# Polynomial attention of one layer, reworked: pairs of tiles, projections in split passes, scores in 32-row tiles of the PE array

## What was changed

Layer 0 gets a function of its own, `polynomial_attention`; layer 1 keeps the old one. A step now handles a pair of tiles (16 pairs). The weights and the normalised, transposed input are split into high and low float32r parts, and all three projections become three passes of float32r matmuls, 256 columns each, instead of float32 ones. GpSimd no longer spreads the queries. Instead, each score matmul uses 32 rows of the array, which hold two heads; the queries are copied twice from PSUM, each copy scaled by a column (`in_pair`) that holds the factor of the queries in the rows of one of the two heads and zero in the others. Four such matmuls, on four different groups of 32 rows, write four PSUM banks. ScalarE makes the high parts and VectorE the low parts, both straight from PSUM. The remaining work (squares, mask, attended values, output projection) is the same, in a new order.

```diff
@@ -559,6 +559,325 @@
             tile_steps(pe, step, lag=3, peel=6)
+def polynomial_attention(nc, c, X, d):
...
+        wqkv2 = ph.sb("wqkv2", [P, 2, KC, 3 * E], F32R)
...
+        xT = ph.sb("xT", [P, 2, KC, 2 * P], F32R)
+        k2 = ph.sb("k2", [P, 2, 2, KC, 2, P], F32R)
+        q2 = ph.sb("q2", [P, 2, 2, KC, 2, 2, P], F32R)
+        v = ph.sb("v", [P, 2, 2, H, D1])
+        square = ph.sb("square", [P, 2, 4, P])
+        w = ph.sb("w", [P, 4, 4, P])
...
+        ps_s = [ph.ps(f"s{j}") for j in range(4)]
+        ps_o = [ph.ps(f"o{i}") for i in range(2)]
+        ps_a, ps_b = ph.ps("a"), ph.ps("b")
...
+            def step(s, par):
+                if live(s, NP):
+                    wait_apart(pool, var_ready, s + 1, c.passed_pool)
+                    nc.gpsimd.tensor_scalar(rstd[:, par, 0, :], mv[:, par, :, 1], LN_EPS, None,
+                                            ALU.add).then_inc(eps_added, 1)
+                    pool.wait_ge(eps_added, s + 1)
+                    nc.gpsimd.tensor_tensor(rstd[:, par, 1, :], rstd[:, par, 0, :],
+                                            c.minus_half[:, 0:1].to_broadcast([P, 2]), ALU.pow)\
+                        .then_inc(rstd_ready, 1)
+            tile_steps(pool, step, n=NP, lag=0)
+        @block.vector
+        def _(dve):
+            def normalised_heads(t, i):
+                dve.wait_ge(pv_done, 4 * t + 4)
+                heads = ps_o[i][:, 0:H * D1].rearrange("p (h d) -> p h d", d=D1)
+                nc.vector.tensor_scalar(z[:, i, :], heads[:, :, D], 1e-6, None, ALU.add).then_inc(z_ready, 1)
+                dve.wait_ge(z_ready, t + 1)
+                nc.vector.reciprocal(rz[:, i, :], z[:, i, :]).then_inc(rz_ready, 1)
+                dve.wait_ge(rz_ready, t + 1)
+                nc.vector.tensor_tensor(y[:, i, :, :], heads[:, :, 0:D],
+                                        rz[:, i, :].unsqueeze(2).to_broadcast([P, H, D]), ALU.mult)\
+                    .then_inc(y_ready, 1)
+            def weighted(t, u):
+                dve.wait_ge(square_ready, 4 * t + u + 1)
+                wait(dve, pv_done, 4 * (t - 1) + u + 1)
+                nc.vector.scalar_tensor_tensor(w[:, u, :, :], square[:, u % 2, :, :], 1.0,
+                                               mask[:, :].unsqueeze(1).to_broadcast([P, 4, P]),
+                                               ALU.add, ALU.mult).then_inc(w_ready, 1)
...
+            dve.wait_ge(loaded, 16 * 4)
+            dve.wait_ge(w_high, 1)
+            nc.vector.tensor_tensor(wqkv2[:, 1, :, :], wqkv[:, :, :], wqkv2[:, 0, :, :], ALU.subtract)\
+                .then_inc(w_split, 1)
+            def step(s, par):
+                p, a, e = s - 1, s - 2, s - 3
+                pp = 1 - par
+                if live(e, NP):
+                    normalised_heads(2 * e + 1, 1)
+                if live(p, NP):
+                    dve.wait_ge(xT_high, p + 1)
+                    nc.vector.tensor_tensor(xT[:, 1, :, :], ps_a[:, :].rearrange("p (k t) -> p k t", k=KC),
+                                            xT[:, 0, :, :], ALU.subtract).then_inc(xT_ready, 1)
+                for u in range(4):
+                    if live(a, NP):
+                        weighted(2 * a, u)
+                    if u == 2 and live(e, NP):
+                        added(2 * e + 1, 1)
+                if live(p, NP):
+                    dve.wait_ge(k_high, p + 1)
+                    nc.vector.tensor_tensor(k2[:, pp, 1, :, :, :],
+                                            ps_b[:, :].rearrange("p (k i t) -> p k i t", k=KC, i=2),
+                                            k2[:, pp, 0, :, :, :], ALU.subtract).then_inc(k_ready, 1)
+                    dve.wait_ge(q_high, p + 1)
+                    for g in range(KC):
+                        for h2 in range(2):
+                            ins = nc.vector.scalar_tensor_tensor(
+                                q2[:, pp, 1, g, :, h2, :], ps_a[:, g * 2 * P:(g + 1) * 2 * P]
+                                .rearrange("p (i t) -> p i t", i=2), in_pair[:, h2:h2 + 1],
+                                q2[:, pp, 0, g, :, h2, :], ALU.mult, ALU.subtract)
+                    ins.then_inc(q_ready, 1)
+                if live(s, NP):
+                    statistics(s, par)
+                if live(a, NP):
+                    normalised_heads(2 * a, 0)
+                    for u in range(4):
+                        weighted(2 * a + 1, u)
+                        if u == 1 and live(s, NP):
+                            normalise(s, par)
+                        if u == 2:
+                            added(2 * a, 0)
+                elif live(s, NP):
+                    normalise(s, par)
+            tile_steps(dve, step, n=NP, lag=3)
+        @block.scalar
+        def _(act):
+            def squared(t, u):
+                act.wait_ge(s_done, 4 * t + u + 1)
+                wait(act, w_ready, 4 * t + u - 1)
+                nc.scalar.activation(square[:, u % 2, :, :].rearrange("p h t -> p (h t)"), ps_s[u][:, :],
+                                     ACT.Square, bias=1.0).then_inc(square_ready, 1)
...
+            act.wait_ge(loaded, 16 * 4)
+            nc.scalar.activation(wqkv2[:, 0, :, :], wqkv[:, :, :], ACT.Copy).then_inc(w_high, 1)
+            def step(s, par):
+                p, a, e = s - 1, s - 2, s - 3
+                pp = 1 - par
+                if live(p, NP):
+                    act.wait_ge(xT_done, p + 1)
+                    nc.scalar.activation(xT[:, 0, :, :], ps_a[:, :].rearrange("p (k t) -> p k t", k=KC), ACT.Copy)\
+                        .then_inc(xT_high, 1)
+                for u in range(4):
+                    if live(a, NP):
+                        squared(2 * a, u)
+                    if u == 1 and live(e, NP):
+                        heads_out(2 * e + 1, 1)
+                if live(p, NP):
+                    act.wait_ge(k_done, p + 1)
+                    nc.scalar.activation(k2[:, pp, 0, :, :, :],
+                                         ps_b[:, :].rearrange("p (k i t) -> p k i t", k=KC, i=2), ACT.Copy)\
+                        .then_inc(k_high, 1)
+                    act.wait_ge(q_done, p + 1)
+                    for g in range(KC):
+                        for h2 in range(2):
+                            ins = nc.scalar.activation(q2[:, pp, 0, g, :, h2, :],
+                                                       ps_a[:, g * 2 * P:(g + 1) * 2 * P]
+                                                       .rearrange("p (i t) -> p i t", i=2), ACT.Copy,
+                                                       scale=in_pair[:, h2:h2 + 1])
+                    ins.then_inc(q_high, 1)
+                for u in range(4):
+                    if live(a, NP):
+                        squared(2 * a + 1, u)
+                        if u == 1:
+                            heads_out(2 * a, 0)
+                if live(p, NP):
+                    act.wait_ge(v_done, p + 1)
+                    for i in range(2):
+                        ins = nc.scalar.activation(v[:, pp, i, :, 0:D], ps_b[:, i * E:(i + 1) * E]
+                                                   .rearrange("p (h d) -> p h d", h=H), ACT.Copy)
+                    ins.then_inc(v_ready, 1)
+            tile_steps(act, step, n=NP, lag=3)
+        @block.tensor
+        def _(pe):
+            def scores(a, t, i, ap):
+                if i == 0:
+                    pe.wait_ge(k_ready, a + 1)
+                    pe.wait_ge(q_ready, a + 1)
+                wait_apart(pe, square_ready, 4 * t, passed_pe) if live(t - 1, NT) else None
+                for g in range(KC):
+                    for n, (x, z) in enumerate(THREE_PASSES):
+                        for j in range(4):
+                            rows = slice(32 * j, 32 * (j + 1))
+                            mm = nc.tensor.matmul(ps_s[j][:, g * 2 * P:(g + 1) * 2 * P], k2[rows, ap, x, g, i, :],
+                                                  q2[rows, ap, z, g, i, :, :].rearrange("p h t -> p (h t)"),
+                                                  start=(n == 0), stop=(n == 2))
+                            if g == KC - 1 and n == 2:
+                                mm.then_inc(s_done, 1)
+            def attended(t, i, u, ap):
+                pe.wait_ge(w_ready, 4 * t + u + 1)
+                if u == 0:
+                    wait(pe, x_updated, t - 1)
+                for g in range(KC):
+                    for h2 in range(2):
+                        h = 8 * g + 2 * u + h2
+                        mm = nc.tensor.matmul(ps_o[i][:, h * D1:(h + 1) * D1], w[:, u, 2 * g + h2, :],
+                                              v[:, ap, i, h, :], start=True, stop=True)
+                mm.then_inc(pv_done, 1)
...
+            def keys_or_queries(ps, first):
+                for g in range(KC):
+                    for n, (k, (x, z)) in enumerate((k, xz) for k in range(KC) for xz in THREE_PASSES):
```

(157 more changed lines are left out.)

## What the kernel has to compute

```python
def _L0_attn_ref(hidden_states, Wq, Wk, Wv, Wo):
    HEADS = 16
    EPS = 1e-06
    b, t, dim = hidden_states.shape
    h = HEADS
    d = dim // h
    def proj(W):
        return (hidden_states @ W.T).reshape(b, t, h, d).transpose(0, 2, 1, 3)
    q = proj(Wq) * d ** (-0.5)
    k = proj(Wk)
    v = proj(Wv)
    s = jnp.einsum('bhqd,bhkd->bhqk', q, k)
    attn = 1.0 + s + 0.5 * s * s
    causal = jnp.tril(jnp.ones((t, t), dtype=bool))
    attn = jnp.where(causal, attn, 0.0)
    o = jnp.einsum('bhqk,bhkd->bhqd', attn, v)
    z = jnp.sum(attn, axis=-1, keepdims=True) + EPS
    o = o / z
    y = o.transpose(0, 2, 1, 3).reshape(b, t, dim)
    return y @ Wo.T
...
x = x + _L0_attn_ref(_layernorm(x, axis=-1), L0_attn_Wq, L0_attn_Wk, L0_attn_Wv, L0_attn_Wo)
```

## Where the time went without the edit

| | |
|---|---|
| time before, median of 3 runs | 3133.93 us (3127.09 to 3139.85) |
| span of the profiled execution (its own time) | 3139.0 us |
| PE busy, whole span | 2706.9 us (86%) |
| PEld busy | 2097.2 us (67%) |
| DVE busy | 1822.5 us (58%) |
| POOL busy | 1343.0 us (43%) |
| ACT busy | 1029.9 us (33%) |
| loads of the stage's weights issued | 851.97 us |

### Its profile

The page is one execution under the profiler, slowest core; times in us unless marked ns, Lnnn a source line. Parts: engine busy times, 40 slices in busy tenths (PEclk is TensorE's granted clock), DMA queues, the critical chain, the costliest instruction groups (busy, mean ns, idle before and its releaser), DMA issues. The chain is left out here.

```text
span 3139.0 us, 53504 instructions
## 1 busy us (share of the span) xinstructions
PE 2706.9 (86%) x15354; PEld 2097.2 (67%) x15367; DVE 1822.5 (58%) x5556; ACT 1029.9 (33%) x2261; POOL 1343.0 (43%) x1347
## 2 busy tenths in 40 slices
PE   4999999999899999627999999987888999957774
PEld 4999999999778888524655555545666888843332
DVE  3666666666489999572223333335555555547773
ACT  2555545555311111001112222221114555534442
POOL 3455544445277777216710000007753344412564
PEclk9999999999889999558999999995559999978996
DMA  3000000000160000106512222226640000000001
GB/s 132 22 21 20 20 27 20 20 20 13 45 211 0 0 0 0 39 22 224 198 61 77 77 77 77 77 85 228 223 168 17 1 0 0 0 28 0 1 0 54
DMA packets 110752, 180.85 MB, mean 58 GB/s; under 512 B 13521, under 2 KB 86226, under 8 KB 109266
## 3 DMA queue, kind: packets, MB, share of 16 engines
q1 hardware_dynamic: 74914, 114.79, 11.1%
q0 software_dynamic: 12288, 33.57, 3.0%
q10 hardware_dynamic: 23472, 31.54, 2.9%
HBM read 116.93 MB, written 62.91 MB: 57 GB/s over the span
## 5 line engine op out<-in xcount | busy, mean ns | idle before, releaser
L657 POOL TENSOR_TENSOR sa_apart<-sa_other,g_head_mask 128x1024 fp32r<-128x1024 f32 (+1 forms) x192 | 400.4, 2112 | 62.0 <-DVE sa_plain L714 41.1
L405 ACT ACTIVATE xa_prob<-xa_neg_s,xa_neg_max 128x256 f32<-128x256 f32 x512 | 233.0, 502 | 272.3 <-DVE xa_neg_max L298 272.3
L254 POOL TENSOR_TENSOR xa_qz<-xa_q,g_head_mask 128x512 fp32r<-128x512 f32 x256 | 266.3, 1073 | 109.1 <-DVE xa_q L361 109.1
L1299 PE MATMUL ex_ps_h<-moew_w,ex_xT 128*128 x576 | 286.7, 620 | 21.1 <-DVE ex_xT L1357 9.9
L298 DVE CUSTOM_DVE_ANT_0 xa_neg_s<-xa_ps_s,xa_mask 128x256 f32<-128x256 f32 x512 | 197.0, 422 | 175.0 <-PE xa_ps_s L445 174.1
L814 PEld LDWEIGHTS sa_ps_o<-sa_v,sa_w 128*128 128x128 f32 x2048 | 266.7, 199 | 45.3 <-DVE sa_w L686 37.3
L814 PE MATMUL sa_ps_o<-sa_v,sa_w 128*128 128x17 f32 x2048 | 261.5, 261 | 19.6 <-DVE sa_w L686 19.4
L472 PEld LDWEIGHTS xa_ps_o<-xa_v,xa_probT 128*128 128x128 f32 x2048 | 259.3, 193 | 12.5 <-ACT xa_probT L412 3.9
L795 PE MATMUL sa_ps_s<-sa_apart,sa_plain 128*128 128x512 f32 x640 | 261.0, 506 | 5.8 <-POOL sa_apart L657 4.7
L472 PE MATMUL xa_ps_o<-xa_v,xa_probT 128*128 128x34 f32 x2048 | 254.5, 269 | 1.7 <-ACT xa_probT L412 1.4
L445 PE MATMUL xa_ps_s<-xa_kT,xa_qz 128*128 128x256 f32 x1536 | 246.2, 296 | 1.8 <-POOL xa_qz L254 1.8
(11 more groups left out here) (258 smaller groups left out, 5536.6 us busy)
## 6 DMA issues: line engine op xcount, KB each, us to landing
expert_rows<-sa_zero SPq DMA_DIRECT2D x12, 1536.0 KB, 13.9
ex_xg<-expert_rows SPq DMA_DIRECT2D x144, 128.0 KB, 2.0
expert_outs<-ex_y ACTq DMA_DIRECT2D x144, 128.0 KB, 1.7
xa_ctxT<-in_ctxT_dram SPq DMA_DIRECT2D x32, 512.0 KB, 3.3
xb_ctxT<-in_ctxT_dram SPq DMA_DIRECT2D x32, 512.0 KB, 5.1
xb_ctx_rows<-in_ctx_rows_dram SPq DMA_DIRECT2D x32, 512.0 KB, 3.7
moew_w<-in_moe_w_dram ACTq DMA_DIRECT2D x8, 1024.0 KB, 5.4
g_x<-in_x_dram SPq DMA_DIRECT2D x4, 1024.0 KB, 10.2
```

What stands on the lines that cost most here:

```text
L254: ins = nc.gpsimd.tensor_tensor(qz[:, pp, part, g, b, :].rearrange("p (h t) -> p h t", h=HG), q2[:, pp, part, g, b * T:(b + 1) * T].unsque ...
L405: ins = nc.scalar.activation(prob[:, u % 2, i, :], neg_s[:, u % 2, i, :], ACT.Exp, bias=neg_max[:, u % 2, i:i + 1], scale=-1.0)
L657: ins = nc.gpsimd.tensor_tensor(apart[:, par, part, k, :, :], other[:, par, part, k, :].unsqueeze(1).to_broadcast([P, HG, P]), c.head_mask ...
L1299: mm = nc.tensor.matmul(ps_h[1 - par][:, :], xT[:, 1 - par, k, :], c.w1[:, own, k, :], start=(k == 0), stop=(k == KC - 1))
```

## Expected

PE was to set the pace: 16 to 20 us a pair plus a possible 1 or 2 us wait, taken as 18.3. Saving 16 times 6.5 or 104 us, minus 15, gains 89: 3045 us, range 3010 to 3088.

## Timing with the edit

New time over old: 0.9768, so faster.

The kernel takes 3063.04 us (median of 4 runs, 3058.43 to 3068.09) against 3134.06 us before: a ratio of 0.9768 (95% interval 0.9741 to 0.9796), or 71 us less. The forecast was 89 us less.

What follows compares the result with a forecast made beforehand.

Steps and rivals of the forecast that it cites:

- GpSimd out of VectorE's way: In VectorE's work for a pair: without GpSimd's query products, eight maskings fall from 11.4 to 5.4 us.
- VectorE's work: In the changed attention stage: VectorE's sum estimated at 13 us a pair, so it should not set the pace.
- ScalarE's: In the changed attention stage: eight squares of 0.60 us and the copies, 9 us a pair, not setting the pace.
- Scores in 32-row tiles: PE's score matmuls: 6.2 us a pair if run one after another, about 2 to 3 us if four run side by side.
- The rival: 32-row score tiles neither overlap nor hide weight loads: scores 11 us, a pair 26 us, about 3170 us; slower given 0.03.
- Projections: PE's projection matmuls for a pair: 36 times 0.13 us, or 4.7 us.
- The price of a pair: PE's time for two tiles in the changed stage: 16 to 20 us summed, 18.3 us chosen, against 24.8 us before.
- a wait: Chain from finished queries through copies, remainders, statistics and division to transposed heads: may add 1 or 2 us a pair.
- Fill and drain: At the stage's ends: splitting the weights and longer filling and emptying with pairs cost some 15 us of the gain.

## Afterwards

### Why the prediction was right in direction and 18 us too low

The measured cause first. The kernel became 71 us faster (3134.06 to 3063.04 us) because PE has less to do for two tiles and hardly waits any more, now that GpSimd does not slow VectorE: a pair takes 20.4 us instead of 25.1. Of that, PE's busy time fell from 23.6 to 20.0 us a pair and its idle time from 1.5 to 0.4 us. The largest saving is in the scores, which took 6.2 us a pair at full clock (eight units of 0.78 us) and take 1.8 us now. About 56 us more would have come if the same shift had not lowered PE's granted clock in the stage from 0.91 to 0.78: with attended values of 68 columns in place of 17 the clock stayed up, and the kernel took 3009.19 us.

- **GpSimd out of VectorE's way.** The prediction had the masking step fall from 1.43 to 0.68 us; it took 0.69 us. It put VectorE's work at 13 us a pair and ScalarE's at 9, so that neither sets the pace; they were 12.2 and 8.5 us. It treated this as clearing VectorE from the path, with PE's sum as the gain. In the new order the weight is larger: with products as long as before running on GpSimd again, read by nobody, the kernel took 3171.98 us, 108 us more than without them, because PE waited 55 us in 260 for maskings of 1.43 us on average, and its clock was 0.72. In the kernel before, PE waited only 14.4 us in 260 for maskings. So the free GpSimd is a condition of the gain; the prices of the parts do not add up to 71 us.
- **Scores in 32-row tiles.** Forecast at 2 to 3 us a pair if four run side by side; two tiles take 1.8 us at full clock. With the scores forced to all 128 rows, 24 matmuls took 2.96 us instead of 0.91, and the kernel lost 38 us. The rival (tiles that don't overlap, 3170 us) did not occur.
- **Projections.** Forecast at 4.7 us a pair; about 4.9 us at full clock (twelve in 1.5 us, twelve in 1.6 us, and two times six in 0.9 us). But with the projections alone back in float32 the kernel took 3065.01 us at a clock of 0.82, so splitting them made no difference that shows. What the pairs and the new order by themselves are worth, no run shows.
- **The price of a pair is the step that failed.** Its price before, 24.8 us, was 397 us divided by 16, from a window that ended 35 us before the stage did; counted by records it was 25.1 us, so that slip cost little. For the price after, the prediction took PE's durations from stretches at full clock, summed them to 16 to 20 us, allowed 1 or 2 us for a wait and chose 18.3; a pair takes 20.4 us, with PE idle for 0.4 us of it. The work was about right: 20.4 us times the clock of 0.78 is 15.9 us at full speed, an estimate on the low side. The clock was left out, though it stood at 0.88 in the stage's row before. With 68 instead of 17 columns in each matmul of the attended values, in the same number and order, the clock was 1.00 in the steady work, a pair took 17.3 us with 0.8 us of PE idle, and the kernel 3009.19 us. At full clock the forecast would thus have been 36 us too high, 1 us of it for each of the 16 pairs, most of the rest in fill and drain.
- **Fill and drain.** The prediction took off 15 us for splitting weights and for filling with pairs. The stage outside 16 pairs is 431.7 - 16 x 25.1 = 30 us before and 362.0 - 16 x 20.4 = 36 us after, so it cost about 6 us. The pairs brought 76 us where 104 were forecast, and fill and drain took 6 where 15 were: the two errors partly cancelled, and that the total came within 18 us is in part luck.
- **What lowered the clock.** Before, each unit of attended values (17 columns a matmul, 0.81 us) was followed by three score passes of 512 columns on all rows (0.78 us) or by projections. The change shrinks the scores to 0.91 us a tile and on 32 rows a matmul, and gathers the attended values into runs of 32 passes with nothing dense inside a run. That these matmuls are so narrow is a cause, as the 68-column kernel shows: the columns alone were changed, and the clock stayed at 1.00. They are not the only condition, since the kernel before had them too, at 0.91. Halving the runs did not help: it left the same work (16.0 us at full speed) and lowered the clock further, to 0.67, and the kernel took 3113.69 us. One dense matmul after each four heads raised the clock to 0.85, full-row scores to 0.84, float32 projections to 0.82. Why splitting the runs made it worse stays open; there the projections of the values, dense work, were also parted by attended values.

The Trainium skill's page "TensorE: Matmul & The Clock Gate", section "Part 1: The HAM clock gate (the "warmup" mystery)", has the clock depend on how busy PE has been. The trace agrees that the clock follows PE's own activity, but a busy record isn't enough: PE was busy 254.9 of 260 us and had 0.78, the 68-column kernel was busy 219.0 of 230 us and had 1.00.

### What to carry to other kernels

When a change takes dense columns away from PE, read the granted clock of the stage as well as the busy time: time times clock gives a low estimate of the work at full speed (15.9 us a pair here, where the kernel with the clock at 1.00 took 17.3), and narrow matmuls left behind can lower the clock for all that follows them. A GpSimd elementwise pass that is off the critical path can still have a price if VectorE runs SBUF operations beside it, and where in the order they run decides how long PE waits; look at the same VectorE instruction with and without it. And undo the parts one by one: here 32-row scores and a free GpSimd were worth much, and the split projections nothing that shows.

### What the runs showed of the hardware

- Float32 matmuls of 68 columns start at the same pace as those of 17 (32 passes in 3.52 us against 3.49 us, each pass with a weight load of its own), and the granted clock was 1.00 in steady work where the narrow ones left 0.78.
- Four score matmuls on 32 rows each ran side by side: 24 of 256 columns took 0.91 us, on all 128 rows 2.96 us.
- For a projection of 256 columns, eight float32 passes took 1.73 us at full clock and twelve split float32r passes 1.51 to 1.63 us.
- Order alone can lower the clock: the same instructions, with runs of narrow matmuls halved, had 0.67 instead of 0.78.
- GpSimd products of 128 x 1024 (2.12 us each) beside VectorE stretched a normalising step on SBUF from 0.41 to 1.98 us and a masking step from 0.69 to 1.43 us on average; the update of x, which also reads PSUM, stayed at 0.41 us, and a reciprocal of 16 columns on SBUF at 0.25 us.
